# Transposing the next group's rows inside the feed-forward layer, and an inverse root by Newton steps on DVE

**Profiler page.** The page is one execution under the profiler, slowest core; times in us unless marked ns, Lnnn a source line. Parts: engine busy times, 40 slices in busy tenths (PEclk is TensorE's granted clock), DMA queues, the critical chain, the costliest instruction groups (busy, mean ns, idle before and its releaser), DMA issues.

```text
span 5419.1 us, 88534 instructions
## 1 busy us (share of the span) xinstructions
PE 4340.5 (80%) x19107; PEld 2899.5 (54%) x19107; DVE 4729.2 (87%) x15426; ACT 3275.5 (60%) x8869; POOL 3206.0 (59%) x3369
## 2 busy tenths in 40 slices
PE   7998777777777777655978888888888888887997
PEld 3444344344444344433656666666666666665555
DVE  5887999999999999554879999999999999995555
ACT  2888777778777777100356666666666666662222
POOL 2003777777777777775177777777777777750000
PEclk9999999999999999877999999999999999998999
DMA  5433333333333333336577777777777777771000
GB/s 170 132 127 115 105 106 105 105 105 106 105 106 103 103 105 104 106 106 117 173 207 216 214 211 212 209 212 212 211 209 211 212 212 211 210 199 33 6 16 25
DMA packets 345901, 778.96 MB, mean 144 GB/s; under 512 B 75010, under 2 KB 176407, under 8 KB 345381
## 3 DMA queue, kind: packets, MB, share of 16 engines
q0 software_dynamic: 214560, 659.39, 42.9%
q1 hardware_dynamic: 125411, 110.05, 6.5%
q10 hardware_dynamic: 5410, 3.83, 0.3%
HBM read 691.39 MB, written 81.59 MB: 143 GB/s over the span
## 4 chain that ended last, share of the span: by engine, by line
PE 41%; DVE 33%; issue 16%; ACT 4%; DVEq 3%; POOL 1%; DMA 0%; SPq 0%; ACTq 0%
PE pb L1524 11%; PE pb L851 7%; DVE walk_s L978 5%; DVE node_a L1670 4%; PE pb L1508 4%; DVE node_a L1018 4%; PE pb L1894 4%; ACT walk_s L713 4%; PE pb L407 4%; PE pb L1903 3%; PE pb L778 2%; DVE big L1628 2%; DVE walk_s L977 2%; DVE big L932 2%; DVEq L326 2%
## 5 line engine op out<-in xcount | busy, mean ns | idle before, releaser
L1488 POOL DMA_INDIRECT big<-kv_table,walk_s x1664 | 1581.0, 950 | 568.3 <-issue 477.9
L704 POOL DMA_INDIRECT big<-xt_table,big x1616 | 1547.4, 958 | 534.0 <-issue 490.9
L713 ACT ACTIVATE walk_s<-walk_s,big 128x128 bf16<-128x128 bf16 x4704 | 1497.2, 390 | 421.6 <-DVE walk_s L978 398.7
L851 PE MATMUL pb<-big,walk_s 128*128 128x256 f32 x3232 | 1027.4, 414 | 251.2 <-issue 131.0
L1524 PE MATMUL pb<-big,early 128*128 128x264 f32 x3328 | 843.1, 397 | 105.3 <-issue 85.4
L1018 DVE TENSOR_TENSOR node_a<-node_a,pb 128x256 f32 x1616 | 662.7, 410 | 247.5 <-PE pb L851 236.5
L1508 PE MATMUL pb<-node_a,hot_t 128*128 x3328 | 819.5, 390 | 29.5 <-issue 23.2
L851 PEld LDWEIGHTS pb<-big,walk_s 128*128 128x128 f32 x3232 | 617.8, 207 | 391.1 <-DVE walk_s L1042 160.2
L778 PE MATMUL pb<-walk_s 128*128 128x384 bf16 x1568 | 531.7, 339 | 343.2 <-ACT walk_s L713 314.1
L1524 PEld LDWEIGHTS pb<-big,early 128*128 128x128 f32 x3328 | 604.7, 192 | 226.4 <-issue 118.0
L1508 PEld LDWEIGHTS pb<-node_a,hot_t 128*128 128x128 f32 x3328 | 604.2, 192 | 112.9 <-issue 48.1
(11 more groups left out here) (281 smaller groups left out, 5583.4 us busy)
## 6 DMA issues: line engine op xcount, KB each, us to landing
xt_table<-big SPq DMA_DIRECT2D x98, 512.0 KB, 2.9
big<-kv_table,walk_s POOLq DMA_INDIRECT x1664, 3.7
big<-xt_table,big POOLq DMA_INDIRECT x1616
pens<-pen_table SPq DMA_DIRECT2D x832, 12.1 KB
kv_table<-big SPq DMA_DIRECT2D x49, 256.0 KB, 2.0
x_store<-big SPq DMA_DIRECT2D x49, 128.0 KB, 2.0
big<-in_x POOLq DMA_DIRECT2D x48, 128.0 KB, 3.3
big<-x_store SPq DMA_DIRECT2D x6, 1024.0 KB, 8.5
```

Of the source, the lines that this page charges most:

```text
L704: e.indirect_dma_start(sum_rows[:, q % SUM_ROWS, k, :], None, xt_table, bass.IndirectOffsetOnAxis(ap=idx_all[:, i:i + 1], axis=0))\
L713: ins = e.activation(hot_v[:, t % SORT_HOTS, v, :], hot_q[:, t % SORT_HOTS, :], ACT.Copy, scale=byte[:, t:t + 1])
L851: e.matmul(pb[:, SUM_AT + i % SUM_BANKS, 0:D], sum_hot[:, i % SUM_HOTS, :], sum_rows[:, q % SUM_ROWS, k, :], start=True, stop=True).then_i ...
L1488: e.indirect_dma_start(rows[:, q % ROW_RING, k, 0:2 * D], None, kv_table, bass.IndirectOffsetOnAxis(ap=src_i[:, i:i + 1], axis=0))\
```

**Timings so far.**

- median of 3 runs: 5421.11 us (5417.09 to 5423.7)
- profiled execution: 5420.85 us, its span 5419.1 us
- busy share of the span: PE 80%, PEld 54%, DVE 87%, ACT 60%, POOL 59%
- feed-forward phase: 4893.6 to 5414.7 us, the last tenth of the span

**Reference program.**

```python
def layer_norm(x, g, b):
    mu = jnp.mean(x, axis=-1, keepdims=True)
    var = jnp.mean((x - mu) ** 2, axis=-1, keepdims=True)
    return (x - mu) * jax.lax.rsqrt(var + EPS) * g + b
...
attn_out = _mhsa(h, edge_bias, src, dst, Wq, Wk, Wv, Wp, bp)      # ends in out @ Wp + bp
h1 = layer_norm(h + attn_out, ln1_g, ln1_b)
ffn_out = jax.nn.gelu(h1 @ W1 + b1, approximate=False) @ W2 + b2
return layer_norm(h1 + ffn_out, ln2_g, ln2_b)
...
x = _layernorm(x + _L1_gnn_ref(...), axis=-1)
```

**Modification.** Two things. First, on PE and ACT, `net_in` no longer transposes its own rows. `turn_group` on PE and `keep_group` on ACT do that for the group ahead: a second group of a chunk is transposed within the first layer of the first group, after its block f = 3; the first group of the next step's chunk is transposed in the step before, ahead of `project` where the step has fewer than two groups, and between `project` and the second `net_out` where it has two. `turns` is numbered accordingly. Second, ACT's square root and its two semaphores are gone; DVE adds EPS into a new tile `root_x` and calls `inverse_root` over its 24 columns.

```diff
+        root_x, root_t = sb("root_x", 3 * CHUNK), sb("root_t", 3 * CHUNK)
...
+        def next_group(n):
+            return groups_of(n - 1)[:1]
+
         turns = {}
         for n in range(STEPS):
-            for key in [("h1", w) for w in chunk(n - 2)] + [("att", w) for w in chunk(n)]:
+            net = groups_of(n - 2)
+            for g in net[1:]:
+                for w in groups[g]:
+                    turns["h1", w] = len(turns)
+            ahead = [("h1", w) for g in next_group(n) for w in groups[g]]
+            after = [("att", w) for w in chunk(n)]
+            for key in after + ahead if len(net) > 1 else ahead + after:
                 turns[key] = len(turns)
...
                 for k, ws in now:
-                    c(e.tensor_scalar(rs[:, 0, k, 0:len(ws)], moments[k][:, ws[0]:ws[-1] + 1, 1], EPS, None, ALU.add))
-                e.sem_inc(s_vars, 1)
-                e.wait_ge(s_rooted, n + 1)
-                c(e.reciprocal(roots_s[:, 0:3 * CHUNK], roots_s[:, 0:3 * CHUNK]))
+                    c.add(e.tensor_scalar(xs[:, k, 0:len(ws)], moments[k][:, ws[0]:ws[-1] + 1, 1], EPS, None, ALU.add))
+                c.upto(c.n)
+                inverse_root(e, c, roots_s[:, 0:3 * CHUNK], root_x[:], root_t[:])
...
-            def net_in(g):
+            def turn_group(g):
+                for w in groups[g]:
+                    f_h1.done(e, w)
+                    turn("h1", w)
+
+            def net_in(g, following):
                 ws = groups[g]
                 cols = len(ws) * P
-                for w in ws:
-                    f_h1.done(e, w)
-                    turn("h1", w)
                 f_turned.done(e, turns["h1", ws[-1]])
                 for f in range(FC):
...
                     ins.then_inc(f_w1.sem, 1)
+                    if f == FC // 2 - 1 and following is not None:
+                        turn_group(following)
...
-                for g in net:
-                    net_in(g)
+                for g, following in zip(net, net[1:] + [None]):
+                    net_in(g, following)
                 if net:
                     net_out(net[0])
+                if len(net) < 2:
+                    for g in next_group(n):
+                        turn_group(g)
                 project(chunk(n))
+                if len(net) > 1:
+                    for g in next_group(n):
+                        turn_group(g)
                 for g in net[1:]:
                     net_out(g)
...
-                if chunk(n) or chunk(n - 2) or chunk(n - 3):
-                    e.wait_ge(s_vars, n + 1)
-                    e.activation(roots_s[:, 0:3 * CHUNK], roots_s[:, 0:3 * CHUNK], ACT.Sqrt).then_inc(s_rooted, 1)
```

More of the change, by code:

```diff
@@ L1739, in build @@
         phase(sync=x_tables, gpsimd=x_gather, scalar=x_scalar, tensor=x_tensor, vector=x_vector)
-        s_fc, s_rooted, s_vars = sem("s_fc"), sem("s_rooted"), sem("s_vars")
+        s_fc = sem("s_fc")
         f_att, f_turn, f_turned, f_proj, f_z, f_h1, f_w1, f_gelu, f_w2, f_y, f_out = (
@@ L1779, in f_vector @@
             rs = roots_s[:].rearrange("p (v k i) -> p v k i", v=2, k=3)
-            c(e.memset(roots_s[:], 1.0))
+            xs = root_x[:].rearrange("p (k i) -> p k i", k=3)
+            c(e.memset(root_x[:], 1.0))
             def z(w):
@@ L1932, in f_scalar, with keep_group @@
             e.wait_ge(s_fw, 48)
[L1934 to L1937, removed]
+            def keep_group(g):
+                for i, w in enumerate(groups[g]):
                     t = turns["h1", w]
@@ L1943, in net @@
                         .then_inc(f_turned.sem, 1)
+            def net(g, following):
+                ws = groups[g]
+                cols = len(ws) * P
                 for f in range(FC):
@@ L1949, in net, with keep_attention @@
                                  bias=b1c[:, f:f + 1]).then_inc(f_gelu.sem, 1)
[L1951 to L1954, removed]
+                    if f == FC // 2 - 1 and following is not None:
+                        keep_group(following)
+            def keep_attention(ws):
+                for w in ws:
                     t = turns["att", w]
@@ L1960, in f_scalar @@
                         .then_inc(f_turned.sem, 1)
-                if chunk(n) or chunk(n - 2) or chunk(n - 3):
-                    e.wait_ge(s_vars, n + 1)
-                    e.activation(roots_s[:, 0:3 * CHUNK], roots_s[:, 0:3 * CHUNK], ACT.Sqrt).then_inc(s_rooted, 1)
+            for n in range(STEPS):
+                net_now = groups_of(n - 2)
+                for g, following in zip(net_now, net_now[1:] + [None]):
+                    net(g, following)
+                if len(net_now) < 2:
+                    for g in next_group(n):
+                        keep_group(g)
+                keep_attention(chunk(n))
+                if len(net_now) > 1:
+                    for g in next_group(n):
+                        keep_group(g)
         phase(sync=f_io, vector=f_vector, tensor=f_tensor, scalar=f_scalar)
```

**Effect.** The edit saved 0.66% of the run time.

The changed kernel takes 5381.81 us (median of 4 runs, 5380.68 to 5390.3) against 5419.1 (4 runs, 5413.9 to 5423.7): ratio 0.9934, 95% interval 0.9922 to 0.9946, so 36 us faster (the medians lie 37.3 apart). The profiled execution took 5382.02 us, its span 5380.1.

What follows compares the result with a forecast made beforehand. TensorE was taken to bound the feed-forward phase. Gains 37.5 + 1.9 + 16.0 = 55.4 us, less 18.75 given back to DVE waits and roots, net 36.6: from 5420.85 to 5384 us, range 5367 to 5400.

Steps and rivals of the forecast that it cites:

- Part 1: the rows are transposed earlier: TensorE's step boundaries and first layers: 37.5 us net at boundaries, 1.9 inside first layers, 16.0 of clock gained.
- The two table loads go: ACT, each step: the loads for Sqrt and Gelu leave, both priced at nothing.
- The four-window boundary: TensorE between steps: transposing four windows costs 1.4 us after the change, against 5.4 at the boundary shown.
- The clock: TensorE's first layers: 16.0 us back at full clock; 2.0 lost behind step 9's pause.
- The root: DVE: 14 Newton instructions of 0.21 us; a root takes 4.0 us, 2.15 more than before, bounds 3.8 to 5.6.
- The new waits: TensorE waiting for DVE: step 3 1.0 us, step 4 1.2, step 9 5.1 plus 2.0 of clock, step 10 3.0.
- The ends: Roots waited for at the phase's ends: 2.15 us in step 0, 4.3 for steps 12 and 13 behind the last layer.
- The slack of steps 5 to 8: Second layer's third window: DVE ready at 33.5 us, wanted at 37.2; slack 3.7 us, no loss.
- the clock held at the boundaries: Answers a rival, 10%: short pauses take TensorE's clock down, 16.0 us not gained, four cost some 2 each: 5408.
- DVE's lag was not covered: Answers a rival, 12%: DVE finishes while TensorE is occupied, steps 3, 4, 9, 10 give back nothing: 5372.
- the loads cost nothing beyond their length: Answers a rival, 3%: ACT's table loads cost up to 2.57 us in six four-window boundaries, 15.4 us, so 5369.
- The dear root: Rival, 3%: DVE's root becomes the bound; about 8.7 us a root eats the gain, 9.4 gives 5429.

Runs made afterwards that it cites:

- e1: Kernel before the change with only the root moved to DVE by Newton steps, transposes left in place: 5381.73 us, ratio 0.9935.
- e5: Kernel before the change, with only ACT's Sqrt placed behind the next step's first copies instead of ahead of them: 5387.92 us, ratio 0.9934.
- e2: Changed kernel with ACT's Sqrt and the reciprocal kept as before, so only the transposes are moved: 5395.97 us, ratio 0.996.
- e9: Changed kernel with two Newton steps instead of four and final scaling behind the second layer's read in steps with at most one group: 5362.97 us, ratio 0.99.
- e4: Changed kernel with eight Newton steps in the root instead of four: 5403.89 us, ratio 0.9977.
- e7: Changed kernel with twelve Newton steps in the root instead of four: 5443.72 us, ratio 1.0038.
- e8: Changed kernel with DVE's final scaling moved behind the second layer's read in steps with at most one group: 5384.7 us, ratio 0.9929.

**Why the prediction was right in its time, and wrong in its reason.**

- **The time**: 5384 forecast, 5381.81 measured; in the phase 36.6 forecast, 36.8 measured.
- **The step that failed** is "Part 1: the rows are transposed earlier", which booked the boundaries' 37.5 us and the clock's 16.0 to the moved turns. It had the chain right (DVE, Sqrt, copy, transpose, copy) but did not ask which single cut opens it. Part 2 takes the Sqrt out of that chain, and ACT's order alone does as well (e1, e5). Part 1 by itself left the Sqrt ahead of the Gelu: a wait for Gelu of 27 us that the prediction did not price, because it only ever summed the parts with both made (e2). "The two table loads go" could be priced at nothing in the order of before, where they lay in ACT's idle time; in e2 the one for the Gelu lies on the path, 1.28 of each wait. Taking the Sqrt between them off ACT was 35.0 of the 36.8 us (e1).
- **What part 1 is worth in place**: a four-window boundary costs 1.31 us instead of e1's 1.94, but then PE runs further ahead of DVE and waits 5.28 us in step 9 at a fallen clock (9.61) instead of 3.09 (7.57), and 3.82 in step 10 instead of 3.07. Net 1.8 in the phases, nothing that the totals show.
- **The four-window boundary**: 1.4 us forecast, 1.31 measured. **The clock**: 16.0 and 2.0 forecast, net 14; TensorE's busy time fell by 16.8 in all, from 12.2 + 4.6 expected in the first layers 13.2 + 3.4. It held at the boundaries as forecast, but the reason given, that no pause is longer than the 2.30 us across which it stayed at 1.00, is no rule: in e2 it fell behind 2.02.
- **The root**: 4.0 us forecast, 3.98 measured; 0.21 an instruction forecast, and 0.217 apart in the rows.
- **The new waits**: step 9 5.1 forecast, 5.28 measured, and 2.0 of clock, 2.04 measured (9.61 against the 7.57 of e9); step 4 1.2 against 1.43, step 3 1.0 against 0.87, step 10 3.0 against 3.82. Missed there: the clock falls behind step 10's wait too (0.52; 8.61 us instead of 7.07 in the first layer of step 11, and 2.07 instead of 1.13 in the project).
- **The ends**: 2.15 forecast at the start and 2.15 measured (from the first turn to the first of step 1's attention 13.14 us instead of 10.99); 4.3 forecast behind the last matmul, where 12.3 became 17.4, so 5.1.
- **Luck in the sum**: given back were 2.15 + 0.87 + 1.43 + 5.28 + 2.04 + 3.82 + 2.48 + 5.1 = 23.2 us, not 18.75 (2.48 is the clock behind step 10's wait). As the phase came out 36.8 shorter, the gains were 60.0, not 55.4. Most of that is clock: 13.2 + 3.4 + 1.5 that step 11's layer gave back again + 2.0 in the one-window layer (6.6 to 4.6 us), which the forecast left out, make 20.1 instead of 16.0. Two misses of some 4.5 us cancel; that forecast and result agree to 0.2 is luck.
- **The slack of steps 5 to 8**: 3.7 us forecast for the fullest, step 6, and 2.2 by e4. It did not bite with four Newton steps, so it cost the forecast nothing.
- **The rivals**: the clock held at the boundaries; DVE's lag was not covered; the loads cost nothing beyond their length (e5 keeps all 23 of them: the Gelu starts at 5092.69, 0.02 us behind the load of 5091.39 + 1.28, and so the 1380 ns of drain that the Trainium skill gives in "ScalarE: Activation LUTs", What ACT_TABLE_LOAD costs, appear in no row here). The dear root is real, but only at more than twice the length (9.2 us a root, e7).

**What to carry to other kernels.**

When a wait passes through an engine that works in order, look at what stands ahead of the late instruction in that engine's queue, and whether the two need each other at all: here a Sqrt waiting for DVE held back copies that did not depend on it, and putting them first was worth the whole change. When a change cuts one chain in two places, price each cut alone before adding them; a right total does not tell which cut did it. And work moved off a follower onto the engine that lags behind shows up first in the steps with the least work on the leading one.

**What the hardware showed that was not expected.**

How long TensorE pauses did not decide by itself whether its granted clock fell. It held behind 1.41, 2.01 and 3.09 us (e9, e5, e1) and fell behind 2.71, 3.82 and 5.28 (e8, after). One kernel does both: in e2 the same 2.02 us pause was followed by 5.40 us for eight records of matmuls into step 6 and by 3.70 into step 7. And e1, which held at 1.00 behind 3.09 us in step 9, fell behind 3.07 in step 10, where four records of the project took 2.07 us instead of 1.13, at a granted clock of 0.50 (5330.60 to 5332.50):

```profile
5329.56 0.61 PE L1881 MATMUL pb<-ident,node_a 128*128 128x128 f32 x2 [3.07 <-DVE node_a L1840]
5330.65 2.07 PE L1916 MATMUL pb<-big,hot_t 128*128 128x256 f32 x4 [0.47 <-ACT hot_t L1959]
```

What else decides was not tried here and stays open. Where a fall lasted into a layer it cost 1.5 to 2.4 us there (8.61 against 7.07, 9.93 against 7.57); e1's layer behind the project was back at 7.17.
